# Eight chained image strips and four attended-row buffers in the projection phase of an attention and deformable-convolution kernel

### What does this kernel compute?

```python
x = x + window_attention(group_norm(x))    # 16 x 16 windows, 8 heads, then @ proj_w.T + proj_b
x = x + deformable(group_norm(x))          # v = x @ value_w.T + b; 9 taps x 8 groups at learned offsets,
                                           # bilinear samples * mask, summed, then @ out_w.T + b
```

### What does the change do?

The image is cut in eight strips of 1 MB. Two strips are loaded, then the rows of four groups, the next strip, the rows of the next four groups, and so on. The strips alternate between two semaphores, and each load waits for the strip two before it and for the store of the same strip of the image before. The final stores are eight strips as well, each waiting for the one two before it. Attended rows have four buffers instead of two (the value rows move to the next two places of the ring), and GpSimd adds the projection bias strip by strip. The main loop is as it was.

```diff
+ATTS = 4
+STRIPS = 8
...
-        att = vring[:, 0:2, 0:COLS * C].rearrange("p s (r c) -> p s r c", c=C)
-        vrow = vring[:, 2:4, 0:COLS * C].rearrange("p s (r c) -> p s r c", c=C)
+        att = vring[:, 0:ATTS, 0:COLS * C].rearrange("p s (r c) -> p s r c", c=C)
+        vrow = vring[:, ATTS:ATTS + 2, 0:COLS * C].rearrange("p s (r c) -> p s r c", c=C)
...
-                sp.wait_ge(stored, count(64 * b))
-                for n in range(4):
-                    sp.dma_start(x1[:, n * QUARTER:(n + 1) * QUARTER],
-                                 at(x, b * (C * PIX) + n * QUARTER, [[PIX, P], [1, QUARTER]])).then_inc(x_in, 16)
-                with sp.Fori(0, NA // 2) as i:
-                    for par in range(2):
-                        a = b * NA + 2 * i + par
-                        sp.wait_ge(a_done, count(a))
...
+                def load_strip(n, par, half):
+
+                    sp.wait_ge(stored[par], count(16 * (b * (STRIPS // 2) + half + 1)))
+                    sp.sem_inc(sp_passed, 1)
+                    sp.wait_ge(x_in[par], count(16 * (b * (STRIPS // 2) + half)))
+                    sp.sem_inc(sp_passed, 1)
+                    sp.dma_start(x1[:, bass.ds(n * STRIP, STRIP)],
+                                 at(x, b * (C * PIX) + n * STRIP, [[PIX, P], [1, STRIP]])).then_inc(x_in[par], 16)
+
+                def load_attended(n):
+                    for place in range(ATTS):
+                        a = b * NA + ATTS * n + place
                         sp.wait_ge(a_done, count(a))
                         sp.sem_inc(sp_passed, 1)
-                        sp.wait_ge(att_in[par], count(8 * (a - par)))
-                        sp.sem_inc(sp_passed, 1)
-                        sp.dma_start(att[:, par], at(attended, a * (COLS * W * C), [[C, P], [W * C, COLS], [1, C]])) \
-                          .then_inc(att_in[par], 16)
+                        sp.dma_start(att[:, place], at(attended, a * (COLS * W * C), [[C, P], [W * C, COLS], [1, C]])) \
+                          .then_inc(att_in[place], 16)
+
+                load_strip(0, 0, 0)
+                load_strip(1, 1, 0)
+                with sp.Fori(0, STRIPS // 2 - 1) as i:
+                    for par in range(2):
+                        load_attended(2 * i + par)
+                        load_strip(2 * i + par + 2, par, i + 1)
+                for par in range(2):
+                    load_attended(STRIPS - 2 + par)
...
-                for n in range(4):
-                    sp.dma_start(at(out, b * (C * PIX) + n * QUARTER, [[PIX, P], [1, QUARTER]]),
-                                 x1[:, n * QUARTER:(n + 1) * QUARTER]).then_inc(stored, 16)
-            sp.wait_ge(stored, count(64 * B))
+                sp.sem_inc(sp_passed, 1)
+                with sp.Fori(0, STRIPS // 2) as i:
+                    for par in range(2):
+                        n = 2 * i + par
+                        sp.wait_ge(stored[par], count(16 * (b * (STRIPS // 2) + i + STRIPS // 2)))
+                        sp.sem_inc(sp_passed, 1)
+                        sp.dma_start(at(out, b * (C * PIX) + n * STRIP, [[PIX, P], [1, STRIP]]),
+                                     x1[:, bass.ds(n * STRIP, STRIP)]).then_inc(stored[par], 16)
...
-                pool.wait_ge(x_in, count(64 * (b + 1)))
-                pool.sem_inc(pool_passed, 1)
-                with pool.Fori(0, NA) as i:
-
-                    rows = x1[:, bass.ds(i * (COLS * W), COLS * W)].rearrange("p (r w) -> p r w", w=W)
-                    nc.gpsimd.tensor_tensor(rows, rows, bproj_sb[:].unsqueeze(1).to_broadcast([P, COLS, W]),
-                                            ALU.add).then_inc(b_added, 1)
+                with pool.Fori(0, STRIPS // 2) as i:
+                    for par in range(2):
+                        pool.wait_ge(x_in[par], count(16 * (b * (STRIPS // 2) + i + 1)))
+                        pool.sem_inc(pool_passed, 1)
+                        with pool.Fori(0, NA // STRIPS) as j:
...
-            for ahead in (a_done, v_done):
-                pe.sem_inc(ahead, 1)
+            pe.sem_inc(a_done, ATTS - 1)
+            pe.sem_inc(v_done, 1)
...
-                        dve.wait_ge(a_done, count(a + 2))
+                        dve.wait_ge(a_done, count(a + ATTS))
```

More of the change, by code:

```diff
@@ L831, in deformable @@
         d_gm = sem("d_gm")
-        x_in = sem("x_in")
-        att_in = [sem("att_in0"), sem("att_in1")]
+        x_in = [sem("x_in0"), sem("x_in1")]
+        att_in = [sem(f"att_in{n}") for n in range(ATTS)]
         a_done = sem("a_done")
@@ L871, in deformable @@
         res_ready = sem("res_ready")
-        stored = sem("stored")
+        stored = [sem("stored0"), sem("stored1")]
         sp_passed = sem("d_sp_passed")
@@ L887, in deformable @@
         out_chan = out.rearrange("b c h w -> b c (h w)")
-        QUARTER = PIX // 4
+        STRIP = PIX // STRIPS
         cols = x1[:].rearrange("p (y x) -> p x y", x=W)
@@ L917, in _ @@
             sp.sem_inc(off_stored, 16 * RING_O)
+            for par in range(2):
+                sp.sem_inc(stored[par], 16 * (STRIPS // 2))
             for t, src in ((wproj_sb, w_proj), (wvalue_sb, w_value), (wom_sb, w_om), (wout_sb, w_out),
@@ L934, in _, with load_attended @@
             with sp.Fori(0, B) as b:
-                sp.wait_ge(stored, count(64 * b))
-                for n in range(4):
-                    sp.dma_start(x1[:, n * QUARTER:(n + 1) * QUARTER],
-                                 at(x, b * (C * PIX) + n * QUARTER, [[PIX, P], [1, QUARTER]])).then_inc(x_in, 16)
-                with sp.Fori(0, NA // 2) as i:
-                    for par in range(2):
-                        a = b * NA + 2 * i + par
+                def load_attended(a, place):
+                    sp.wait_ge(a_done, count(a))
+                    sp.sem_inc(sp_passed, 1)
+                    sp.dma_start(att[:, place], at(attended, a * (COLS * W * C), [[C, P], [W * C, COLS], [1, C]])) \
+                      .then_inc(att_in[place], 16)
@@ L1005, in _ @@
                 sp.wait_ge(res_ready, count((b + 1) * GROUPS))
-                for n in range(4):
-                    sp.dma_start(at(out, b * (C * PIX) + n * QUARTER, [[PIX, P], [1, QUARTER]]),
-                                 x1[:, n * QUARTER:(n + 1) * QUARTER]).then_inc(stored, 16)
-            sp.wait_ge(stored, count(64 * B))
+                sp.sem_inc(sp_passed, 1)
[3 more added lines that the diff above has]
+                        sp.wait_ge(stored[par], count(16 * (b * (STRIPS // 2) + i + STRIPS // 2)))
+                        sp.sem_inc(sp_passed, 1)
+                        sp.dma_start(at(out, b * (C * PIX) + n * STRIP, [[PIX, P], [1, STRIP]]),
+                                     x1[:, bass.ds(n * STRIP, STRIP)]).then_inc(stored[par], 16)
+            for par in range(2):
+                sp.wait_ge(stored[par], count(16 * (B + 1) * (STRIPS // 2)))
         @block.gpsimd
@@ L1053, in _ @@
             with pool.Fori(0, B) as b:
-                pool.wait_ge(x_in, count(64 * (b + 1)))
-                pool.sem_inc(pool_passed, 1)
-                with pool.Fori(0, NA) as i:
-                    rows = x1[:, bass.ds(i * (COLS * W), COLS * W)].rearrange("p (r w) -> p r w", w=W)
-                    nc.gpsimd.tensor_tensor(rows, rows, bproj_sb[:].unsqueeze(1).to_broadcast([P, COLS, W]),
-                                            ALU.add).then_inc(b_added, 1)
+                with pool.Fori(0, STRIPS // 2) as i:
+                    for par in range(2):
+                        pool.wait_ge(x_in[par], count(16 * (b * (STRIPS // 2) + i + 1)))
+                        pool.sem_inc(pool_passed, 1)
+                        with pool.Fori(0, NA // STRIPS) as j:
+                            rows = x1[:, bass.ds(((2 * i + par) * (NA // STRIPS) + j) * (COLS * W), COLS * W)] \
+                                .rearrange("p (r w) -> p r w", w=W)
+                            nc.gpsimd.tensor_tensor(rows, rows, bproj_sb[:].unsqueeze(1).to_broadcast([P, COLS, W]),
+                                                    ALU.add).then_inc(b_added, 1)
                 steps, off_now = [0], [None]
@@ L1198, in _ @@
             with pe.Fori(0, B) as b:
[L1199 to L1202, removed]
+                with pe.Fori(0, NA // ATTS) as i:
+                    for place in range(ATTS):
+                        a = b * NA + ATTS * i + place
+                        pe.wait_ge(att_in[place], count(16 * (b * (NA // ATTS) + i + 1)))
                         pe.wait_ge(a_read, count(a))
                         for r in range(COLS):
-                            mm = nc.tensor.matmul(sum_ps[:, par, r * W:(r + 1) * W], att[:, par, r, :], wproj_sb[:],
+                            mm = nc.tensor.matmul(sum_ps[:, place % 2, r * W:(r + 1) * W], att[:, place, r, :], wproj_sb[:],
                                                   start=True, stop=True)
```

### What did one profiled run look like?

How to read it: one execution, slowest core, us unless ns; L and a number is a source line. 1 busy time by engine, 2 the same in 40 slices (tenths; PEclk the granted TensorE clock), 3 DMA queues, 4 the chain that set the end, 5 groups by cost and what they waited for, 6 DMA issues and landing times.

```text
span 3428.3 us, 78376 instructions
## 1 busy us (share of the span) xinstructions
PE 2764.2 (81%) x22424; PEld 2218.6 (65%) x22424; DVE 2720.5 (79%) x6553; ACT 1881.8 (55%) x3529; POOL 1102.3 (32%) x1525
## 2 busy tenths in 40 slices
PE   0599999999999999993666999987936689989986
PEld 0365556565556565563556888887825578888886
DVE  5488888888888888883556999998924589999996
ACT  0488888888888888881262444332202634434331
POOL 0333333333333333324115321345231151114550
PEclk9999999999999999996798999998956999999998
DMA  6788888888888888884343333332263433333334
GB/s 219 126 140 142 142 140 143 137 142 142 142 140 142 137 142 142 141 129 152 102 137 82 99 99 97 99 101 81 87 241 100 135 103 100 97 98 98 103 87 161
DMA packets 348311, 432.45 MB, mean 126 GB/s; under 512 B 41968, under 2 KB 274816, under 8 KB 344048
## 3 DMA queue, kind: packets, MB, share of 16 engines
q1 hardware_dynamic: 336240, 423.85, 55.6%
q0 software_dynamic: 11904, 6.44, 1.6%
HBM read 283.33 MB, written 147.09 MB: 126 GB/s over the span
## 4 chain that ended last, share of the span: by engine, by line
DVE 21%; DMA 11%; issue 7%; PE 7%; POOL 4%; POOLq 1%; DVEq 1%; SPq 1%; ACT 1%; ACTq 0%
DVE prod L1504 13%; DMA vring<-attended 4%; DMA vring<-vals 3%; DVE tt L1488 3%; DMA vals<-vring 2%; PE sum_ps L1265 2%; PE sum_ps L1205 2%; DVE x L1515 2%; DMA o_sel<-off_out,pos 1%; POOL gath L1081 1%; PE wt_ps L1243 1%; DVE my L1483 1%; POOLq L1088 1%; DVE vring L1428 1%; PE om_ps L1228 1%
## 5 line engine op out<-in xcount | busy, mean ns | idle before, releaser
L585 ACT ACTIVATE prob<-sbias,nmax 128x256 f32<-128x256 f32 x2048 | 904.8, 501 | 196.2 <-DVE nmax L672 194.1
L1504 DVE TENSOR_TENSOR prod<-vring,wt_ps 128x1920 f32<-128x1920 f32 (+3 forms) x512 | 903.1, 1817 | 57.7 <-DMA vring<-vals 49.1
L672 DVE CUSTOM_DVE_ANT_0 sbias<-s_ps,nbias 128x256 f32<-128x256 f32 x2048 | 766.6, 420 | 224.8 <-PE s_ps L477 212.4
L1265 PE MATMUL sum_ps<-d_ident,prod 128*128 128x128 f32 x6400 | 759.2, 276 | 23.0 <-DVE prod L1504 23.0
L490 PE MATMUL pt_ps<-a_ident,prob 128*128 128x128 f32 x4096 | 644.5, 280 | 133.9 <-ACT prob L585 131.2
L1265 PEld LDWEIGHTS sum_ps<-d_ident,prod 128*128 128x128 f32 x6400 | 723.2, 143 | 37.5 <-DVE prod L1504 30.5
L490 PEld LDWEIGHTS pt_ps<-a_ident,prob 128*128 128x128 f32 x4096 | 447.6, 140 | 277.5 <-DVE probT L681 118.4
L477 PE MATMUL s_ps<-stack 96*128 96x256 bf16 x2048 | 396.4, 275 | 9.8 <-DMA stack<-parts_dram 9.8
L681 DVE COPY probT<-pt_ps 128x512 f32<-128x512 f32 x512 | 351.6, 687 | 11.7 <-PE pt_ps L490 11.7
L421 POOL CAST parts<-qk 128x1024 bf16<-128x1024 f32 x64 | 66.3, 1036 | 860.4 <-ACT qk L578 860.4
L1243 PE MATMUL wt_ps<-tt,d_ident 128*128 128x144 f32 x2304 | 319.8, 296 | 0.0
(11 more groups left out here) (166 smaller groups left out, 3500.8 us busy)
## 6 DMA issues: line engine op xcount, KB each, us to landing
stack<-parts_dram SPq DMA_DIRECT2D x768, 128.0 KB, 7.5
vring<-vals SPq DMA_DIRECT2D x270, 320.0 KB, 2.9
parts_dram<-parts SPq DMA_DIRECT2D x64, 768.0 KB, 6.6
off_out<-off SPq DMA_DIRECT2D x64, 432.0 KB, 3.5
strips<-x SPq DMA_DIRECT2D x68, 256.0 KB, 3.5
a_stats_in<-x SPq DMA_DIRECT2D x16, 1024.0 KB, 4.9
far_sums<-nothing SPq DMA_DIRECT2D x64, 256.0 KB, 2.1
attended<-on SPq DMA_DIRECT2D x256, 64.0 KB
```

The source lines that it names most:

```text
L585: ins = nc.scalar.activation(prob[:, n % 4, half, :], sbias[:, n % SBIAS, half, :], ACT.Exp, bias=nmax[:, n % SBIAS, half:half + 1], scale ...
L672: ins = nc.vector.tensor_tensor_reduce(out=sbias[:, n % SBIAS, half, :], in0=s_ps[:, n % 2, half, :], in1=nbias[:, h, half, :], scale=1.0, ...
L1265: mm = nc.tensor.matmul(sum_ps[:, par, r * H:(r + 1) * H], prod[:, r % 2, dx, dy * C:(dy + 1) * C], ident[:], start=(r + dx + dy == 0), st ...
L1504: nc.vector.tensor_tensor(prod[:, r % 2, first:last].rearrange("p a (t c) -> p (a t) c", c=CG), vring[:, at:at + wide].rearrange("p a (t c ...
```

### What were the times without the change?

| | before |
|---|---|
| device time, median of 3 | 3431.49 us (3427.7 to 3433.02) |
| profiled execution, own time | 3429.93 us |
| its span | 3428.3 us |
| busy: PE, DVE, ACT, POOL | 81%, 79%, 55%, 32% |
| mean granted TensorE clock | 0.943 |

### Did it help?

Change in run time: -2.2%.

The changed kernel takes 3355.28 us (median of 4 runs, 3350.4 to 3359.56) against 3429.72 us before (four runs, where the table before has three): a ratio of 0.9782, 95% interval 0.9765 to 0.9799, or 74.4 us less. The predicted time was 3366 us. The profiled execution is the fastest of the four, 3350.4 us with a span of 3348.7 us, so the two traces differ by 79.6 us of span, 5.2 us more than the medians.

| piece | before | after | difference |
|---|---|---|---|
| first load to first product, image 1 | 22.96 | 8.52 | -14.4 |
| projection phase, image 1 | 81.1 | 54.7 | -26.4 |
| first store to next load | 22.9 | 24.3 | +1.3 |
| first load to first product, image 2 | 23.1 | 8.7 | -14.4 |
| projection phase, image 2 | 83.6 | 56.1 | -27.5 |

A forecast was written before the change was run, and what follows sets the result against it. The prediction took projection to be bound by unoverlapped image loads at its starts and the attended loads' round trip, next by the value phase's group pace. Sum: 3431.5 - 28 (starts) - 40 (pace) + 3 (stores) = 3366 us, range 3346 to 3390.

The forecast's parts named there:

- the load's round trip: Projection phase: attended rows land after 2.8 us; four buffers take that round trip out of the 2.53 us group loop.
- The shorter starts: Start of each image's projection: first rows follow two strips instead of the whole image, roughly 14 us off each.
- The pace of a group: Projection phase: a group falls from 2.53 us to 1.9 us, 32 x 0.63 = 20 us per image.
- the next limit: Projection with four buffers: the value phase, with the same matmuls, shows 1.68 us a group at clock 1.00.
- One reading: First projection: attended loads end 59.4 of TensorE's 64.4 idle us, some of it the start.
- The hidden strips: Projection phase: the other six strips (17 us) move under the multiplications, where DMA is only 0.33 busy.
- The prediction's rival: Strips do not overlap: store strips wait 32 us, load strips stop their groups 59 us; about 3494 us, slower 0.02.
- The stores: Image stores, now running two at a time with waits: 1.5 us added for each of the two.

### Why was the prediction right, and the gain 9 us larger than forecast?

Forecast was 3366 us, range 3346 to 3390, a gain of 65 us on 3431.5 us. Measured were 3355.28 us, a gain of 74.4 us on 3429.72 us.

**Main cause.** Four buffers for the attended rows instead of two carry most of the gain. The prediction had the mechanism right: they take the load's round trip (product done, load issued, load landed) out of the loop. Alone these buffers took the kernel from 3427.2 to 3368.12 us, 59.1 us, where the whole change takes 74.4 us; loops rewritten for four but with two buffers took 3429.74 against 3431.74 us, no change. With two buffers a buffer could be loaded again only once its product was done, and the load landed 2.8 us later, so two groups took 5.1 us. With four, the load has two further groups' time to arrive. The Trainium skill, "DMA: Bandwidth & Descriptors", section "Anatomy of one DMA — SWDGE (gpsimd) path", says that a transfer issued by GpSimd has a fixed cost near 2 us, mostly completion, plus its bytes; by its fit 256 KB would be an estimated 2.6 us. The trace has 2.8 us for these loads, which SyncE issues, so the fit comes near here.

**The shorter starts: right.** The prediction took 14 us off each image's start, since the first rows follow two strips instead of eight. The trace shows 14.4 us for both (22.96 to 8.52 us, 23.1 to 8.7 us).

**The pace of a group: mis-sized.** This is the step that missed. The prediction named 1.68 us a group, from the value phase, as the next limit, and took 1.9 us for strips in the queue and a late clock: 20 us per image. Measured were 54.7 and 56.1 us for 32 groups, 1.71 and 1.75 us, so 26.4 and 27.5 us. The second phase, moreover, came down from 83.6 us and not from the 81.1 us that the prediction used for both. The limit was read from the wrong phase. With four buffers alone VectorE's addition and statistics ran back to back at 1.48 us a group, and a phase took 50.0 us, 1.56 us a group with its start. The value phase has the same matmuls but other waits: in the 48.6 us stretch of it VectorE waited 27.3 us, in 28 waits, for stores of value rows, which have two buffers themselves.

```profile
DVE vring L1428 <- DMA vals<-vring: 27.3, 28, 1.8
```

The 0.22 us a group that the prediction added for strips and clock was about right: on 1.48 us it gives 1.70 us, beside 1.71 and 1.75 us measured. That 1.71 us also lies near the limit of 1.68 us is chance.

The clock was late for a short time only. In the first image of the changed kernel the mean granted clock is 0.59 in the first 7.2 us of products and 0.99 in the 47.7 us behind them, the two levels being 1.2 and 2.4 GHz (a group's product takes 2.07 or 1.15 us). In the second image it fell once more, to 0.66 from 2515 to 2525 us, where TensorE was idle for 3.3 us, waiting for rows. The stretches, with the clock as the third number from the end:

```profile
1588.10:1595.30 7.20, 7.17 (x38) 7.16 (x39) 4.08 (x7) 0.00 (x0) 7.20 (x7) 0.59 0.92 291
1595.30:1643.00 47.70, 30.38 (x221) 26.02 (x219) 38.82 (x60) 0.00 (x0) 29.09 (x24) 0.99 0.80 252
...
2515.00:2525.00 10.00, 7.29 (x40) 7.11 (x41) 5.95 (x9) 0.00 (x0) 6.47 (x6) 0.66 0.82 254
```

One reading was loose without touching the sum: of the 59.4 us of idle time that attended loads ended, the prediction called some the start. The start is 42.4 us of it; 17.0 us lay between groups.

**What the clock is worth by itself.** With two buffers and extra matmuls that kept TensorE busy, the clock was 0.96 and the kernel 3411.52 us, 15.7 us less. A group still took 2.24 us, because the round trip stayed. With four buffers the clock rose to 0.94 without extra matmuls. An estimate from the 2.07 us of a product at the lower level: 32 groups would need at least 66 us there even with four buffers, more than the 50.0 us measured. So the gain of the buffers includes that of the clock that they bring; no run had four buffers at the lower level.

**The hidden strips: not free.** The prediction moved six strips (17 us of transfer per image) under the products, and allowed for them only within its 1.9 us a group. They cost 54.7 - 50.0 = 4.7 us in the first image and 6.1 us in the second, against four buffers alone; DMA is then 0.82 busy, and TensorE's five later waits for rows in the first image (10.6 us) come where rows queue behind strips. With two buffers the strips are nearly worthless: that kernel took 3422.81 us, 4.4 us less than before, since the phases grew from 81.1 to 95.1 us and from 83.6 to 92.6 us. The prediction's rival, in which each strip stops its groups, is what happened there, though at 14.0 + 9.0 = 23.0 us instead of the 59 us that it was priced at, and without the rival's 32 us of waiting between store strips. Buffers alone and strips alone sum to 63.5 us, the change brings 74.4 us: on top of four buffers the strips are worth some 13 to 15 us (3368.12 to 3355.28 us, in two sessions whose medians of the kernel before differ by 2.5 us).

**The stores: about as taken.** 1.5 us was added for each of the two; the trace has 1.3 and 0.8 us.

Left open: runs of the change spread over 9.2 us, those with four buffers alone over 2.1 us. Only the fastest run of the change has a trace, so the pieces above add up to 79.6 us and not to 74.4 us; how often rows arrive late in the other runs is not known.

### What carries over to other kernels?

Where an engine reads from two buffers that a transfer fills, compare the load's time to landing (2.8 us here) with the time that the other buffer's work takes (1.15 to 2.07 us here). If the landing is longer, try more buffers first. The sign in the profile was an engine that waits for a DMA while the DMA engines are only 0.33 busy. Take the next limit from an engine of the same phase, not from a phase that resembles it. Before a large transfer is laid under a phase on the same queue, give the small loads behind it more buffers: the 1 MB strips cost 4.7 and 6.1 us with four, 14.0 and 9.0 us with two. Measure parts alone: here one part was worth 59 us, the other 4 us, and together they were worth 74 us.

### What was not expected of the hardware?

The next image's load does not overlap the store at all, although its first strip waits by semaphore only for the first stored strip. SyncE issues its transfers in program order, so only the last store strip, which lands after about 4.5 us, could have been overlapped. SyncE issues the last store strip at 2473.86 us and the next image's first strip at 2479.86 us; the chain of the changed kernel shows 4.82 us between them in which it waited for nothing that the profile shows:

```profile
2473.86 0.34 SPq L1035
2474.53 4.82 issue
2479.86 0.38 SPq L953
```

The loop over images turns round there, and the kernel with the strips but two attended buffers has the same 4.82 us. The kernel before may have such a gap too: its last store issue ends at 2499.8 us, and its wait of 12.6 us for the store, which ends at 2518.6 us, begins about 6 us later. There it would lie under the store and cost nothing.

```profile
2495.84 3.98 SPq L1007 DMA_DIRECT2D out<-x  x4
...
SPq L938 <- DMA out<-x: 12.6, 1, 12.6
```

In the Trainium skill, "Runtime: NRT & Kernel Launch", section "Instruction fetch mechanics", a taken branch whose target isn't in the fetched pages stalls for the fetch. A stall of that kind would fit these 4.82 us, but no run here changed the loop, so the cause of the gap was not shown.
